# Layer 1 of the first two groups in plain 32-bit matmuls, with the second group's layer 1 in free layer-2 banks

### What is the reference?

```python
cols = jnp.stack([user_id, NUM_USERS + hour, NUM_USERS + 24 + gender, NUM_USERS + 24 + 2 + age,
                  NUM_USERS + 24 + 2 + NUM_AGES + attribute], axis=1)
linear_part = fm_w[:, cols].sum(axis=2).T + fm_b
face = jnp.stack([gender_emb[gender], attr_emb[attribute], age_emb[age]], axis=1)
face = scale[:, None, :] * jnp.tanh(face)
embeddings = jnp.concatenate([user_emb[user_id][:, None, :], hour_emb[hour][:, None, :], face], axis=1)
so = jnp.square(embeddings.sum(axis=1)) - jnp.square(embeddings).sum(axis=1)
fm = linear_part + 0.5 * so.sum(axis=1)[:, None]
vis = visual @ visu_w.T + visu_b                     # 2048x256 @ 256x64
x = jnp.concatenate([embeddings.reshape(B, 5 * FACE_K), vis], axis=1)
x = jax.nn.relu(x @ w1.T + b1)                       # 384 -> 512
x = jax.nn.relu(x @ w2.T + b2)                       # 512 -> 512
return jax.nn.softmax(fm + x @ w3.T + b3, axis=1)    # 512 -> 2
```

### What was edited?

For groups 0 and 1 the projection (`project_raw`) and the user and visual part of layer 1 (`layer1_raw`) are plain 32-bit matmuls on the data as it arrives: no hi and lo parts of the visual block, the inputs or w1 are made for them. The visual weights get 64 columns of zeros, so that the projection lands in the lower half of the bank directly. The tables' part of layer 1 and all of layer 2 stay split. Group 1 accumulates its layer 1 in the banks `ps_l2[2]` and `ps_l2[3]` and its inputs in `ps_l2[1]`. The order of the loads changes, as does the order of the work on all engines ahead of the loop; the output dots of tile 1 and seed(4) move into the loop's first round. The waits and parameters of the helpers shift by two groups accordingly.

```diff
 EARLY_COLS = FOLD_COLS + 3
-VISW_COLS = 2 * EMB + 1
+VISW_COLS = 2 * P + 1
+RAW_GROUPS = 2
...
         visw_in = sb("visw_in", [P, VISW_COLS])
-        visw = visw_in[:, 0:2 * EMB].rearrange("p (k d) -> p k d", k=2)
-        visb = visw_in[:, 2 * EMB:VISW_COLS]
+        visw_wide = visw_in[:, 0:2 * P].rearrange("p (k d) -> p k d", k=2)
+        visw = visw_wide[:, :, EMB:P]
...
@@ -237,11 +241,15 @@
 
         def xa_bank(g):
 
-            return ps_fm if g == 1 else ps_xa
+            return ps_l2[1] if g == 1 else ps_xa
 
         def inputs_of(g):
 
-            return xa_bank(g)[:, GROUP:2 * GROUP]
+            return xa_bank(g)[:, 0:GROUP] if g < RAW_GROUPS else xa_bank(g)[:, GROUP:2 * GROUP]
+
+        def hidden_bank(g, j):
+
+            return ps_l2[2 + j][:].rearrange("p (m r) -> p m r", m=2) if g == 1 else ps_h[j][:]
 
         def last_half(half):
...
@@ -264,20 +272,20 @@
             sp.wait_ge(bias_zeroed, 1)
             sp.dma_start(fold_bias[LOOKUP:LOOKUP + 1, :], bias1).then_inc(bias_in, 16)
             sp.dma_start(visw_in[:], visu_w).then_inc(visw_in_done, 16)
-            group_in(0)
+            sp.dma_start(vis_in[:, 0], visual[:, 0]).then_inc(visual_in[0], 16)
+            sp.dma_start(vis_in[:, 1], visual[:, 1]).then_inc(visual_in[1], 16)
+            sp.dma_start(lookup_in[:, 0], lookup_inputs[:, 0]).then_inc(lookups_in[0], 16)
+            sp.dma_start(ident[:], identity).then_inc(ident_in, 16)
             sp.dma_start(w1_raw[:], hidden1_w).then_inc(w1_in, 16)
-            sp.dma_start(ident[:], identity).then_inc(ident_in, 16)
-            sp.dma_start(vis_in[:, 1], visual[:, 1]).then_inc(visual_in[1], 16)
-            w2_chunk(0)
-            w2_chunk(1)
-            w2_chunk(2)
-            w2_chunk(3)
             sp.dma_start(lookup_in[:, 1], lookup_inputs[:, 1]).then_inc(lookups_in[1], 16)
+            for k in range(KT):
+                w2_chunk(k)
             sp.dma_start(tab[:, 0:2 * EMB + 2], lookup_tables).then_inc(tab_in, 16)
             sp.dma_start(scale_c[:], scale_cols).then_inc(scale_c_in, 16)
+            group_in(2)
             sp.dma_start(out_b[:], out_rows.rearrange("(a j) n -> a j n", a=1)
                          .to_broadcast([P, 3, HIDDEN])).then_inc(out_rows_in, 16)
-            for g in range(2, GROUPS):
+            for g in range(3, GROUPS):
                 group_in(g)
             sp.wait_ge(probs_done, 3)
...
                                      ACT.Copy).then_inc(vis_rest_done, 1)
 
+            def inputs_raw(g):
+                act.wait_ge(xa_ready, g + 1)
+                nc.scalar.activation(xa_raw[:, g, :], inputs_of(g), ACT.Identity, bias=visb).then_inc(xa_raw_done, 1)
+
...
             def seed(tile):
 
                 if tile >= 4:
                     act.wait_ge(dots_done, tile - 3)
+                else:
+                    act.wait_ge(h_lo_done, 4)
...
@@ -412,27 +426,23 @@
             act.wait_ge(early_in, 16)
             nc.scalar.activation(fold_t[EMB:P, 0, :], fold_t[EMB:P, 0, :], ACT.Tanh)
             nc.scalar.activation(fold_t[:, 1, :], fold_t[:, 1, :], ACT.Tanh).then_inc(tables_tanh, 1)
-            act.wait_ge(visw_in_done, 16)
-            nc.scalar.activation(r(visw_hi), visw, ACT.Copy).then_inc(visw_hi_done, 1)
-            visual_hi(0, 0)
-            round_scale(0, 0)
             fold_half_hi(0)
             fold_half_hi(1)
-            act.wait_ge(w1_in, 16)
-            nc.scalar.activation(r(w1_hi[:]), w1_raw[:], ACT.Copy).then_inc(w1_hi_done, 1)
-            projection_rest(0)
-            visual_hi(1, 1)
-            inputs_hi(0, 0)
+            round_scale(0, 0)
+            round_scale(1, 1)
+            act.wait_ge(visw_in_done, 16)
+            inputs_raw(0)
             w2_split(0)
             hidden_hi(0, 0, 0)
             w2_split(1)
             hidden_hi(0, 0, 1)
             w2_split(2)
             w2_split(3)
-
-            projection_rest(1)
-            round_scale(1, 1)
-            inputs_hi(1, 1)
+            inputs_raw(1)
+            nc.scalar.activation(r(visw_hi), visw, ACT.Copy).then_inc(visw_hi_done, 1)
+            act.wait_ge(w1_in, 16)
+            nc.scalar.activation(r(w1_hi[:]), w1_raw[:], ACT.Copy).then_inc(w1_hi_done, 1)
+            visual_hi(2, 0)
             act.wait_ge(tab_in, 16)
             nc.scalar.activation(tab[:, EMB:2 * EMB], tab[:, EMB:2 * EMB], ACT.Tanh).then_inc(act_step, 1)
             act.wait_ge(act_step, 1)
@@ -442,21 +452,21 @@
                                  accum_out=tab[:, 2 * EMB + 3:2 * EMB + 4]).then_inc(act_step, 1)
             act.wait_ge(act_step, 2)
             nc.scalar.activation(r(tab_hi[:]), tab[:], ACT.Copy).then_inc(tab_hi_done, 1)
-            visual_hi(2, 0)
+            hidden_hi(1, 1, 0)
+            hidden_hi(1, 1, 1)
+            projection_rest(2)
+            round_scale(2, 0)
             act.wait_ge(out_rows_in, 16)
             seed(3)
             act.wait_ge(scale_c_in, 16)
             fm_scale(0, 0)
-            hidden_hi(1, 1, 0)
-            projection_rest(2)
-            hidden_hi(1, 1, 1)
-            round_scale(2, 0)
-            seed(4)
             user_norms(0)
 
             for g in range(1, GROUPS - 2):
                 parity = g % 2
                 inputs_hi(g + 1, 1 - parity)
+                if g == 1:
+                    seed(4)
                 seed(2 * g + 3)
                 visual_hi(g + 2, parity)
...
@@ -518,25 +528,25 @@
                 scaled_hot(g, parity)
 
             def visual_lo(g, parity):
-                dve.wait_ge(vis_hi_done, g + 1)
+                dve.wait_ge(vis_hi_done, g - 1)
...
@@ -584,45 +594,41 @@
                 nc.vector.tensor_copy(out=fold_bank(half),
                                       in_=fold_bias[:, half * HALF:(half + 1) * HALF]).then_inc(fold_seeded, 1)
 
-            dve.wait_ge(visw_hi_done, 1)
-            nc.vector.tensor_tensor(r(visw_lo), visw, visw_hi,
-                                    ALU.subtract).then_inc(visw_lo_done, 1)
-            visual_lo(0, 0)
-            merge_scale(0, 0)
-            scaled_hot(0, 0)
             fold_half_lo(0)
             fold_half_lo(1)
-            dve.wait_ge(w1_hi_done, 1)
-            nc.vector.tensor_tensor(r(w1_lo[:]), w1_raw[:], w1_hi[:], ALU.subtract).then_inc(w1_lo_done, 1)
-            plain_hot(0, 0)
-            visual_lo(1, 1)
-            sum_projection(0)
-            inputs_lo(0, 0)
+            for g in range(2):
+                merge_scale(g, g)
+                scaled_hot(g, g)
             w2_rest(0)
             hidden_lo(0, 0, 0)
             w2_rest(1)
             hidden_lo(0, 0, 1)
             w2_rest(2)
             w2_rest(3)
-
-            sum_projection(1)
-            make_hots(1, 1)
+            dve.wait_ge(visw_hi_done, 1)
+            nc.vector.tensor_tensor(r(visw_lo), visw, visw_hi, ALU.subtract).then_inc(visw_lo_done, 1)
+            visual_lo(2, 0)
+            plain_hot(0, 0)
+            hidden_lo(1, 1, 0)
+            hidden_lo(1, 1, 1)
+            dve.wait_ge(w1_hi_done, 1)
+            nc.vector.tensor_tensor(r(w1_lo[:]), w1_raw[:], w1_hi[:], ALU.subtract).then_inc(w1_lo_done, 1)
+            dve.wait_ge(tab_hi_done, 1)
+            nc.vector.tensor_tensor(r(tab_lo[:]), tab[:], tab_hi[:], ALU.subtract).then_inc(tab_lo_done, 1)
+            sum_projection(2)
+            plain_hot(1, 1)
+            merge_scale(2, 0)
+            scaled_hot(2, 0)
             dve.wait_ge(out_rows_in, 16)
             output_dots(0)
-            inputs_lo(1, 1)
-            dve.wait_ge(tab_hi_done, 1)
-            nc.vector.tensor_tensor(r(tab_lo[:]), tab[:], tab_hi[:], ALU.subtract).then_inc(tab_lo_done, 1)
-            visual_lo(2, 0)
-            output_dots(1)
             fm_take(0, 0)
-            hidden_lo(1, 1, 0)
-            hidden_lo(1, 1, 1)
-            sum_projection(2)
-            make_hots(2, 0)
+            plain_hot(2, 0)
 
             for g in range(1, GROUPS - 2):
                 parity = g % 2
                 inputs_lo(g + 1, 1 - parity)
+                if g == 1:
+                    output_dots(1)
                 output_dots(2 * g)
                 visual_lo(g + 2, parity)
...
+            def project_raw(g):
+
+                pe.wait_ge(visual_in[g], 16)
+                for k in range(2):
+                    nc.tensor.matmul(inputs_of(g), visw_wide[:, k, :], vis_in[:, g, k, :], start=(k == 0),
+                                     stop=(k == 1))
+
             def transpose_users(g):
 
                 pe.wait_ge(user_in[g], 16 * TILES_PER_GROUP)
-                pe.wait_ge(vis_rest_done, g + 1)
+                if g >= RAW_GROUPS:
+                    pe.wait_ge(vis_rest_done, g - 1)
                 for t in range(TILES_PER_GROUP):
...
+            def layer1_raw(g):
+
+                pe.wait_ge(xa_raw_done, g + 1)
+                for m in range(KT):
+                    last = nc.tensor.matmul(hidden_bank(g, m // 2)[:, m % 2, :], w1_raw[:, m * P:(m + 1) * P],
```

(134 more changed lines are left out.)

### What did one profiled run look like?

How to read it: one execution, slowest core, us unless ns; L and a number is a source line. 1 busy time by engine, 2 the same in 40 slices (tenths; PEclk the granted TensorE clock), 3 DMA queues, 4 the chain that set the end, 5 groups by cost and what they waited for, 6 DMA issues and landing times.

```text
span 90.9 us, 1439 instructions
## 1 busy us (share of the span) xinstructions
PE 83.7 (92%) x470; PEld 68.2 (75%) x470; DVE 66.7 (73%) x181; ACT 48.7 (54%) x148; POOL 39.1 (43%) x45
## 2 busy tenths in 40 slices
PE   4989788998999999999999999999999999999920
PEld 1348456675987987898889878997798878888910
DVE  1446767999959997499449944994499969088971
ACT  5217737846579492667166817681768060880210
POOL 3484000787877877778777740000008701020210
PEclk9999999999999999999999999999999999999999
DMA  0999998999997969410100010000000000000000
GB/s 6 292 286 190 324 203 324 399 406 375 285 142 60 32 18 27 17 4 1 8 1 1 1 1 0 0 0 0 7 0 0 0 0 0 0 0 7 0 0 7
DMA packets 5288, 7.78 MB, mean 86 GB/s; under 512 B 1621, under 2 KB 2081, under 8 KB 5282
## 3 DMA queue, kind: packets, MB, share of 16 engines
q1 hardware_dynamic: 4258, 7.16, 22.6%
q0 software_dynamic: 1024, 0.54, 17.5%
HBM read 7.68 MB, written 0.02 MB: 85 GB/s over the span
## 4 chain that ended last, share of the span: by engine, by line
PE 69%; DVE 13%; DMA 6%; ACT 4%; SPq 3%; issue 2%; ACTq 0%; DVEq 0%
PE ps_l L772 12%; PE ps_l L775 12%; PE ps_l L774 12%; DMA w_raw<-hidden_w 6%; PE ps_h L733 4%; PE ps_h L726 4%; PE ps_h L737 4%; PE ps_h L734 4%; PE ps_h L727 4%; PE ps_xa L709 3%; DVE h_lo L539 2%; DVE w_lo L570 2%; PE ps_fm L758 2%; PE ps_fm L759 2%; PE ps_xa L718 1%
## 5 line engine op out<-in xcount | busy, mean ns | idle before, releaser
L290 POOL DMA_INDIRECT user_rows<-user_emb,emb_idx x16 | 17.5, 1093 | 14.2 <-DMA w_raw<-w 8.0
L557 DVE SCALAR_TENSOR_TENSOR dot_sink<-ps_l,out_b 128x512 f32<-128x512 f32 x24 | 15.6, 689 | 9.9 <-PE ps_l L775 9.9
L772 PE MATMUL ps_l<-w_hi,h_hi 128*128 128x512 f32 x56 | 22.8, 407 | 0.0
L775 PE MATMUL ps_l<-w_hi,h_lo 128*128 128x512 f32 x56 | 22.1, 395 | 0.0
L774 PE MATMUL ps_l<-w_lo,h_hi 128*128 128x512 f32 x56 | 22.1, 395 | 0.0
L302 POOL DMA_INDIRECT fm_rows<-fm_user,fm_idx x16 | 15.4, 961 | 4.9 <-issue 4.9
L399 ACT ACTIVATE ps_l<-out_b 128x512 f32<-128x512 f32 x14 | 8.4, 599 | 8.6 <-DVE dot_sink L557 8.6
L775 PEld LDWEIGHTS ps_l<-w_hi,h_lo 128*128 128x128 f32 x56 | 10.5, 188 | 2.6
L772 PEld LDWEIGHTS ps_l<-w_hi,h_hi 128*128 128x128 f32 x56 | 10.5, 188 | 2.1 <-DVE h_lo L539 0.2
L774 PEld LDWEIGHTS ps_l<-w_lo,h_hi 128*128 128x128 f32 x56 | 10.5, 188 | 1.9
L539 DVE SCALAR_TENSOR_TENSOR h_lo<-ps_h,h_hi 128x512 fp32r<-128x512 f32 x16 | 10.4, 680 | 1.6 <-ACT h_hi L392 1.6
(11 more groups left out here) (121 smaller groups left out, 162.8 us busy)
## 6 DMA issues: line engine op xcount, KB each, us to landing
vis_in<-visual SPq DMA_DIRECT2D x8, 256.0 KB, 7.4
lookup_in<-lookup_inputs SPq DMA_DIRECT2D x8, 256.0 KB, 8.2
w_raw<-w SPq DMA_DIRECT2D x4, 256.0 KB, 7.6
out_b<-out_rows SPq DMA_DIRECT2D x1, 768.0 KB, 8.7
fold_w_sb<-fold_w SPq DMA_DIRECT2D x1, 512.0 KB, 3.7
user_rows<-user_emb,emb_idx POOLq DMA_INDIRECT x16, 7.5
w_raw<-hidden_w SPq DMA_DIRECT2D x1, 256.0 KB, 5.7
fm_rows<-fm_user,fm_idx POOLq DMA_INDIRECT x16
```

The source lines that it names most:

```text
L290: nc.gpsimd.indirect_dma_start(out=user_rows[:, t, :], out_offset=None, in_=user_emb, in_offset=bass.IndirectOffsetOnAxis(ap=emb_idx[:, t: ...
L557: last = nc.vector.scalar_tensor_tensor(out=dot_sink[:, tile % 4, j, :], in0=rows, scalar=0.0, in1=w3_b[:, j, :], op0=ALU.max, op1=ALU.mul ...
L772: nc.tensor.matmul(o, hi, r(w2_hi[:, k, :]), start=(k == 0 and tile < ADDED_TILES), stop=False, skip_group_check=True)
L775: last = nc.tensor.matmul(o, r(h_lo[:, parity, k, tc]), r(w2_hi[:, k, :]), start=False, stop=(k == KT - 1), skip_group_check=True)
```

### How fast was the old version?

| | |
|---|---|
| time, three runs | 94.58 us median (93.14 to 95.36) |
| profiled execution: its own time / span | 93.03 us / 90.9 us |
| busy PE / VectorE (DVE) / ScalarE (ACT) / GpSimd (POOL) | 92% / 73% / 54% / 43% |
| granted TensorE clock | full in all slices |

### Faster or slower?

The edit cost 0.74% of the run time.

| | before | after |
|---|---|---|
| median of 20 runs each | 93.41 us (92.89 to 95.73) | 94.16 us (93.55 to 95.3) |
| span of the profiled execution | 90.9 us | 91.7 us |
| busy PE / DVE / ACT | 83.7 / 66.7 / 48.7 us | 82.2 / 63.9 / 46.6 us |

The changed kernel takes 1.0074 times as long, 95% interval 1.0046 to 1.0102: about 0.7 us slower, although every engine has less to do. The forecast was a small gain.

The account below looks back on a forecast made before the run. TensorE bounds the steady part, VectorE as much the first third; VectorE's 22.3 us plus 9.7 us gives 32.0 us, TensorE's path 32.1 us, so 0.2 to 0.4 us gained of 94.58 us: 94.2 us expected, range 92.8 to 95.6 us.

Parts of the forecast that it names:

- a small gain: Whole kernel: 0.2 to 0.4 us gained of 94.58 us; chance of staying within 2% 0.71.
- the end moves with project(3): From project(3) to the end TensorE runs nearly without holes, so the change is worth how much earlier project(3) starts.
- the move lengthens VectorE's work ahead of it by 1.95 us: Output dots of tile 1 move from before hidden_lo(1) to behind inputs_lo(2), ahead of vis_lo(3): 1.95 us of VectorE.
- the plain matmuls bring TensorE no gain: Layer 1, two groups: 24 passes of 0.12 us become 8 plain matmuls, 2.9 us become some 3.5 us.
- The step that failed: Last hidden_lo(1) ends at 22.3 us: w2's last chunk lands about 1 us later, holding first_layer2 near 18.7 us.
- A term that was mis-sized: VectorE from the end of the last hidden_lo(1) to vis_lo(3): 9.7 us, with projection sum and hots 1.6, w1_lo and tab_lo 0.8.
- the last hand-over: At project(3), starting at 32.35 us, right behind the VectorE subtraction at 31.47 us that makes vis_lo of group 3.
- The feared rival: Gathers land only at 28 us, TensorE stalls before lookups(0), kernel ends at 96.8 us; slower by over 2%: chance 0.13.
- about where the prediction put them: Before transpose_users(2): TensorE free at about 23.7 us, gathers land about 25.5 us; 6.6 us of TensorE work give 32.1 us.

### Why was the prediction wrong?

**The main cause.** The kernel became 0.7 us slower because the output dots of tile 1 were put ahead of the subtraction that makes vis_lo of group 3. VectorE worked without an idle place from the last hidden_lo(1) (it makes the rest of group 1's layer-1 output), at 22.31 us, to that subtraction, at 32.41 us. TensorE was at project(3), group 3's projection, which needs the result, 0.40 us earlier than before, and then waited 0.87 us for it. With those dots moved alone the kernel before took 1.0117 times as long (interval 1.0045 to 1.0189), about 1.1 us; measured from the last hidden_lo(1), its layer 2 of tile 3 came 1.81 us later. With that subtraction put ahead of the dots of tiles 1 and 2, and all the rest of the change in place, the wait was gone and the kernel took 0.9908 times the time of before (0.9854 to 0.9963), or 0.994 against those of the runs of before that had a mean clock of 0.992 or more. So the rest of the change does no harm; whether it gains something is not settled, since the profiled spans, 90.8 and 90.9 us, are about equal.

**What held.** The prediction said that the end moves with project(3), that the move lengthens VectorE's work ahead of it by 1.95 us, and that the plain matmuls bring TensorE no gain. The traces agree: the work behind project(3) starts 0.85 us later and the span is 0.8 us longer; the dots add 1.92 us; the eight records of a group's four plain matmuls take 1.74 us, 0.43 us for each, where a split pass of the same size takes 0.12 us and a group's twelve took 12 x 0.12 = 1.4 us. The Trainium skill, in "FP8 and Floating Point Precision", section "TensorE Precision Notes", says that true 32-bit takes four passes through the array. The ratio here, 3.6, agrees about with that.

**The step that failed.** The prediction put the end of the last hidden_lo(1) at 22.3 us, since w2's last chunk would land about 1 us later and hold the first layer 2 until 18.7 us. It ended at 22.9 us, where the next VectorE work starts (22.92 us). Two things were wrong there. What held the work at first was not w2 but the lookup inputs of group 1: ScalarE waited for them until 12.97 us in round_scale(1), which stands ahead of inputs_raw(0), so that TensorE idled 1.24 us and began layer1_raw(0) at 13.98 us. And the first layer 2 then began at 16.88 us and ended at 19.75 us, not 18.7 us, and TensorE had no idle time in it. In a profile with round_scale(1) put behind inputs_raw(0), hidden_lo(1) came 0.4 us earlier, vis_lo(3) 0.5 us, and the span was 91.2 instead of 91.7 us; the median of the runs, 94.10 against 94.16 us, hardly shows it.

**A term that was mis-sized.** From the end of that hidden_lo(1) to the start of vis_lo(3) the prediction had 9.1 us (9.7 with vis_lo itself); it was 9.5 us. The three dots and the small steps behind them took what was forecast; the projection sum and the hots took 1.87 us (23.83 to 25.70 us) instead of 1.6 us, and w1_lo and tab_lo 0.91 instead of 0.8 us. The two errors, 0.6 and 0.4 us, make the 1.0 us between the forecast 32.0 us for the end of vis_lo(3) and the measured 33.0 us. With a forecast gain of only 0.2 to 0.4 us, that was enough to turn the sign.

**The place it was measured against.** The prediction also took project(3) for the last hand-over of the kernel before and its start for 32.35 us. That is a row of the chain; in the timeline project(3) starts at 32.19 us, which takes about half of the forecast gain away. And the chain comes there on TensorE's own work, from a VectorE result (xa_lo of group 2) that released TensorE at 29.75 us:

```profile
29.12 0.50 DVE xa_lo L533
29.61 0.14 issue
29.75 0.36 PE ps_h L726
```

The half of project(3) that needs vis_lo started at 32.43 us, 0.36 us behind the end of the subtraction (32.07 us); where TensorE does wait for it, as in the changed kernel, it starts 0.14 us behind. So VectorE had some 0.2 us to spare there.

**The feared rival.** Late gathers were to be the way to a slower kernel. They did stall TensorE, by 0.37 us at 25.29 us, about where the prediction put them (25.5 us). But TensorE still came to project(3) 0.40 us earlier than before, and then waited for VectorE. With the gathers of that group sent early, the stall was gone and the kernel took 96.04 us: vis_lo(3) stood 10.0 us behind hidden_lo(1) as in the changed kernel (10.1 us), and only the start of both had moved, by 2 us.

**Luck.** The changed kernel took 94.16 us, almost the 94.2 us that was forecast. That is luck: the forecast started from 94.58 us, the median of three runs of the kernel before, and the median of twenty is 93.41 us.

**What stays open.** How much of the change's other parts helps, and how that divides between the plain matmuls and the new load order, was not separated. The changed kernel with the dots of tile 1 alone put back was not run. Which load holds the start differs between executions: with vis_lo put ahead of the dots, the lookup inputs of group 1 were there at 12.14 us, and layer1_raw(0) began at 14.16 us all the same, in an execution in which the visual inputs landed only at 8.9 us.

### What carries over to other kernels?

Where a phase is bound by one engine's program order, less work on that engine is no gain by itself: VectorE had 2.8 us less to do here, and the kernel was slower. Moving work from beside an idle place into its gap-free run costs its full length less the slack of the engine that waits, here 1.81 of 1.92 us at project(3). Work whose result is needed later (here the dots) belongs behind the operation whose result the bounding engine takes next (here vis_lo). But look for who waits for it in the end: ScalarE's seeds wait for the dots, and with vis_lo ahead of them the next wait of TensorE came through such a seed. An engine's in-order wait for a load that only later work needs also holds all that stands behind it: order instructions by what waits for them, beside the order in which the loads land. And when a predicted gain is smaller than the error of its start time, the direction is not known.

### What did the runs show of the hardware that was not expected?

Two more gathers of 128 short rows among the weight loads went with a landing of w2's last chunk 2.6 us later (GpSimd released at 19.82 instead of 17.26 us) and a kernel slower by 1.9 us. It was one profile, but in those of the changed kernel with other edits GpSimd was released at 16.79 to 17.27 us. The Trainium skill, in "DMA: Bandwidth & Descriptors", section "Issuing engines are not separate DMA queues", says that DMAs from GpSimd and SyncE run on the same engines and interleave; the run fits that.

Idle time in the ramp can cost clock. In the page of the kernel before with the dots moved alone, TensorE idled 2.60 us up to 12.31 us, while the lookup inputs landed late, and the granted clock fell behind it:

```profile
PEclk9999975999999999999999999999999999999999
```

The 5 is the lower of the two levels, 1.2 GHz. The page of the kernel with the gathers sent early has the same row, behind an idle time of 1.82 us up to 11.92 us. In the changed kernel idle times of 0.82 and 1.24 us in the same stretch left the clock full. That the idle time is the cause is what these profiles suggest; no run changed it alone.
